# Four-bit gate and up matmuls on unscaled codes, with the scales applied to partial sums

## What was changed

The gate and up weights are kept as bare codes (an exact 16-bit value), with no low part, in a tile of their own; only the down weights are still scaled and split. Each group of 128 inputs then has two matmuls (high and low activations) into a partial sum of its own, so a chunk has 8 partial sums. The scale depends only on the output, which is the partition, and on the group, so it is a scalar per partition. ScalarE writes the first partial of gate and of up, scaled, into an SBUF accumulator; VectorE adds the other six with scale, two at a time, and the norm steps stand between these pairs. The partial sums share a ring of three PSUM banks. SiLU and the product with up read the SBUF accumulators. Code tiles are converted by ScalarE, without a pass of VectorE and GpSimd; their scales come in one small transfer, and only the down tiles load broadcast scales.

```diff
+        w_gu = s.sb("w_gu", [P, JC, 2, W], F16)
+        w_hi, w_lo = s.sb("w_hi", [P, JC, W], F16), s.sb("w_lo", [P, JC, W], F16)
+        NPART = 2 * KC
+        scl16, gu_scl = s.sb("scl16", [P, JC * NPART], F16), s.sb("gu_scl", [P, JC * NPART], F32)
...
-                    sp.wait_ge(val_ready, m - LOADS + 1)
                 cols = slice(m * W, (m + 1) * W)
-
                 sp.dma_start(words[:, b, :], a["fp4_words"][:, cols].unsqueeze(0).broadcast_to([NIB, WPG, W])).then_inc(loaded[b], 16)
-                sp.dma_start(scl[:, b, :], a["fp4_scales"][cols].partition_broadcast(P)).then_inc(loaded[b], 16)
+                if m == 0:
+                    sp.dma_start(scl16[:, :], a["fp4_gu_scales"]).then_inc(gu_in, 16)
+                if is_down(m):
+                    d = m // KINDS
+                    if d >= 2:
+                        sp.wait_ge(val_ready, d - 1)
+                    sp.dma_start(scl[:, d % 2, :], a["fp4_scales"][cols].partition_broadcast(P)).then_inc(scl_loaded[d % 2], 16)
...
+        def decode_act(act, m):
+
+            if m < 2:
+                return
+            k, d = m - 2, (m - 2) // KINDS
+            if is_down(k):
+                act.wait_ge(val_ready, d + 1)
+                act.activation(w_hi[:, d, :], val[:, d % 2, :], ACT.Copy).then_inc(hi_cut, 1)
+            else:
+                act.wait_ge(bits_ready, k + 1)
+                act.activation(w_gu[:, d, k % KINDS, :], as_f16(k), ACT.Copy, scale=2.0 ** 14).then_inc(code_cut, 1)
...
-            if m >= 2:
-                k = m - 2
+            if m >= 2 and is_down(m - 2):
+                k, d = m - 2, (m - 2) // KINDS
                 dve.wait_ge(bits_ready, k + 1)
-                if k >= 2:
-                    dve.wait_ge(hi_cut, k - 1)
-                    dve.wait_ge(lo_cut, k - 1)
-                dve.scalar_tensor_tensor(out=val[:, k % 2, :], in0=as_f16(k), scalar=FS * 2.0 ** 14, in1=scl[:, k % LOADS, :],
+                dve.wait_ge(scl_loaded[d % 2], 16 * (d // 2 + 1))
+                if d >= 2:
+                    dve.wait_ge(hi_cut, d - 1)
+                    dve.wait_ge(lo_cut, d - 1)
+                dve.scalar_tensor_tensor(out=val[:, d % 2, :], in0=as_f16(k), scalar=FS * 2.0 ** 14, in1=scl[:, d % 2, :],
                                          op0=ALU.mult, op1=ALU.mult).then_inc(val_ready, 1)
...
-        g_ps, u_ps = s.ps("gate"), s.ps("up")
-        ln = LayerNormFront(s, x_sb, ident, half, order=by_nibble, spare=g_ps)
+        g_acc, u_acc = s.sb("g_acc", [P, 2, T], F32), s.sb("u_acc", [P, 2, T], F32)
+        part_ps = [s.ps(f"part{k}") for k in range(RINGS)]
+        ln = LayerNormFront(s, x_sb, ident, half, order=by_nibble, spare=part_ps[0])
...
-            def product(out, j, kind):
-
-                for k in range(KC):
-                    hi, lo = (w[:, j, kind, k * P:(k + 1) * P] for w in (w_hi, w_lo))
-                    pe.matmul(out[:, :], hi, ln.hi[:, k, :], start=(k == 0), stop=False)
-                    pe.matmul(out[:, :], hi, ln.lo[:, k, :], start=False, stop=False)
-                    mm = pe.matmul(out[:, :], lo, ln.hi[:, k, :], start=False, stop=(k == KC - 1))
-                return mm
+            def free(i, n):
+                if n % NPART < 2:
+                    pe.wait_ge(ev["started"].sem, ev["started"].upto(i, 2 * (n // NPART) + n % NPART + 1))
+                else:
+                    pe.wait_ge(ev["folded"].sem, ev["folded"].upto(i, (NPART - 2) * (n // NPART) + n % NPART - 1))
+
+            def partial(i, j, kind, k):
+
+                n = j * NPART + 2 * k + kind
+                if n >= RINGS:
+                    free(i, n - RINGS)
+                out, codes = part_ps[n % RINGS], w_gu[:, j, kind, k * P:(k + 1) * P]
+                pe.matmul(out[:, :], codes, ln.hi[:, k, :], start=True, stop=False)
+                pe.matmul(out[:, :], codes, ln.lo[:, k, :], start=False, stop=True).then_inc(ev["part_ready"].sem, 1)
 
             ln.turned.open(pe)
             def trip(i, first, last):
                 ln.wait_parts(pe, i)
-                def decoded(j, kind):
+                pe.wait_ge(ev["folded"].sem, ev["folded"].upto(i, 0))
+                pe.wait_ge(ev["started"].sem, ev["started"].upto(i, 0))
+                for j in range(JC):
                     if first:
-                        pe.wait_ge(hi_cut, KINDS * j + kind + 1)
-                        pe.wait_ge(lo_cut, KINDS * j + kind + 1)
-
-                for j in range(JC):
-                    decoded(j, 0)
-                    pe.wait_ge(ev["silu_ready"].sem, ev["silu_ready"].upto(i, j))
-                    product(g_ps, j, 0).then_inc(ev["gate_ready"].sem, 1)
-                    decoded(j, 1)
-                    pe.wait_ge(ev["h_ready"].sem, ev["h_ready"].upto(i, j))
-                    product(u_ps, j, 1).then_inc(ev["up_ready"].sem, 1)
+                        pe.wait_ge(code_cut, 2 * (j + 1))
+                        if j >= 2:
+                            pe.wait_ge(hi_cut, j - 1)
+                            pe.wait_ge(lo_cut, j - 1)
+                    for k in range(KC):
+                        for kind in range(2):
+                            partial(i, j, kind, k)
                     if 1 <= j < JC - 1:
                         down(i, j - 1)
...
-                decoded(JC - 1, 2)
-                if not last:
-                    pe.wait_ge(ev["silu_ready"].sem, ev["silu_ready"].upto(i))
+                if first:
+                    pe.wait_ge(hi_cut, JC)
+                    pe.wait_ge(lo_cut, JC)
+                if not last:
+                    pe.wait_ge(ev["folded"].sem, ev["folded"].upto(i))
                     ln.transposes(pe, i + 1, range(0, 2))
...
+            def start(i, j):
+                for kind, acc in enumerate((g_acc, u_acc)):
+                    n = j * NPART + kind
+                    act.wait_ge(ev["part_ready"].sem, ev["part_ready"].upto(i, n + 1))
+                    if j >= 2:
+                        if kind:
+                            act.wait_ge(ev["h_ready"].sem, ev["h_ready"].upto(i, j - 1))
+                        else:
+                            act.wait_ge(ev["silu_ready"].sem, ev["silu_ready"].upto(i, j - 1))
+                    act.activation(acc[:, j % 2, :], part_ps[n % RINGS][:, :], ACT.Copy, scale=gu_scl[:, n:n + 1]).then_inc(ev["started"].sem, 1)
+
             def trip(i, first, last):
                 for j in range(JC):
                     if first:
                         decode_between(act, decode_act, j)
-                    act.wait_ge(ev["gate_ready"].sem, ev["gate_ready"].upto(i, j + 1))
+                    start(i, j)
+                    act.wait_ge(ev["folded"].sem, ev["folded"].upto(i, (NPART - 2) * (j + 1) - 1))
                     if j >= 2:
                         act.wait_ge(ev["h_ready"].sem, ev["h_ready"].upto(i, j - 1))
-                    act.activation(silu[:, j % 2, :], g_ps[:, :], ACT.Silu, scale=1.0 / (XS * FS)).then_inc(ev["silu_ready"].sem, 1)
+                    act.activation(silu[:, j % 2, :], g_acc[:, j % 2, :], ACT.Silu, scale=1.0 / XS).then_inc(ev["silu_ready"].sem, 1)
                     act.wait_ge(ev["h_ready"].sem, ev["h_ready"].upto(i, j + 1))
...
+            act.wait_ge(gu_ready, 1)
...
+            def fold(i, j, k, kind):
+                n, acc = j * NPART + 2 * k + kind, (g_acc, u_acc)[kind]
+                dve.wait_ge(ev["part_ready"].sem, ev["part_ready"].upto(i, n + 1))
+                if k == 1:
+                    dve.wait_ge(ev["started"].sem, ev["started"].upto(i, 2 * j + kind + 1))
+                else:
+                    dve.wait_ge(ev["folded"].sem, ev["folded"].upto(i, (NPART - 2) * j + 2 * (k - 2) + kind + 1))
+                dve.scalar_tensor_tensor(out=acc[:, j % 2, :], in0=part_ps[n % RINGS][:, :], scalar=gu_scl[:, n:n + 1], in1=acc[:, j % 2, :],
+                                         op0=ALU.mult, op1=ALU.add).then_inc(ev["folded"].sem, 1)
...
+                    between = []
                     for _ in range(1 if j == BEHIND else 2):
                         if behind and j != BEHIND + 1:
-                            behind.pop(0)()
+                            between.append(behind.pop(0))
                     if ahead and j >= AHEAD and j != AHEAD + TT + 1:
-                        ahead.pop(0)()
+                        between.append(ahead.pop(0))
+                    for k in range(1, KC):
+                        for kind in range(2):
+                            fold(i, j, k, kind)
+                        if k < KC - 1 and between:
+                            between.pop(0)()
+                    while between:
+                        between.pop(0)()
                     dve.wait_ge(ev["silu_ready"].sem, ev["silu_ready"].upto(i, j + 1))
-                    dve.wait_ge(ev["up_ready"].sem, ev["up_ready"].upto(i, j + 1))
+                    dve.wait_ge(ev["folded"].sem, ev["folded"].upto(i, (NPART - 2) * (j + 1)))
```

(72 more changed lines are left out.)

## The program it belongs to

```python
nib = w[:, :, None] >> shifts & jnp.uint32(15)
vals = _FP4_LUT[nib.astype(jnp.int32)].reshape(out_f, in_p * 8)   # 0, 0.5, 1, 1.5, 2, 3, 4, 6 and negatives
s_full = jnp.repeat(scales_f16.astype(jnp.float32).T, group_size, axis=1)   # one scale per output and 128 inputs
return vals * s_full
...
h = _silu(gate) * up            # gate, up: x (512 wide) times W_gate_up, 2 * 1408 outputs
y = h @ W_down.T                # 1408 to 512
```

## Where the time went without the edit

| what | value |
|---|---|
| median of 3 runs | 3931.2 us (3930.75 to 3951.88) |
| the profiled execution's own time | 3944.44 us |
| its span | 3942.4 us |
| TensorE busy | 3214.7 us, 82% |
| VectorE busy | 2150.2 us, 55% |
| ScalarE busy | 1105.9 us, 28% |
| GpSimd busy | 960.5 us, 24% |
| mean granted TensorE clock | 0.889 of 2.4 GHz |
| first and last gate matmul on x high | 3207.5 and 3917.1 us from the start |

### Profiler output for the unedited kernel

How to read it: one execution, slowest core, us unless ns; L and a number is a source line. 1 busy time by engine, 2 the same in 40 slices (tenths; PEclk the granted TensorE clock), 3 DMA queues, 4 the chain that set the end, 5 groups by cost and what they waited for, 6 DMA issues and landing times. The chain is left out here.

```text
span 3942.4 us, 71784 instructions
## 1 busy us (share of the span) xinstructions
PE 3214.7 (82%) x28992; PEld 1884.8 (48%) x28992; DVE 2150.2 (55%) x4235; ACT 1105.9 (28%) x2096; POOL 960.5 (24%) x772
## 2 busy tenths in 40 slices
PE   4889788897988744999984877877787769999998
PEld 2676666666776731444432333333343324444443
DVE  5444645546554336888885566566656565333232
ACT  3123121232322114333332332233233322111121
POOL 0011211112111114777771111111111123111111
PEclk9889898998999655999997888988898879999999
DMA  2000000000000023000001000000000032000000
GB/s 86 7 12 2 33 31 6 33 2 33 23 2 22 13 73 119 1 0 0 0 1 62 1 1 1 1 1 1 1 1 1 1 76 57 11 21 11 11 11 22
DMA packets 40859, 78.10 MB, mean 20 GB/s; under 512 B 4104, under 2 KB 8968, under 8 KB 40584
## 3 DMA queue, kind: packets, MB, share of 16 engines
q1 hardware_dynamic: 40584, 74.06, 5.8%
HBM read 57.27 MB, written 16.78 MB: 19 GB/s over the span
## 5 line engine op out<-in xcount | busy, mean ns | idle before, releaser
L2159 DVE TENSOR_REDUCE ra_mx<-ra_s 128x1 f32<-128x128 f32 (+3 forms) x512 | 227.4, 485 | 108.2 <-PE ra_s L1928 102.6
L2542 DVE SCALAR_TENSOR_TENSOR fp_h<-fp_up,fp_silu 128x512 f32<-128x512 f32 x88 | 60.9, 692 | 396.1 <-issue 196.6
L1171 DVE SCALAR_TENSOR_TENSOR da_acc<-da_b,da_taps,da_acc 128x511 f32<-128x511 f32 (+2 forms) x216 | 161.6, 748 | 146.6 <-ACT da_acc L892 141.5
L2066 ACT ACTIVATE ra_prob<-ra_t 128x512 f32<-128x512 f32 (+3 forms) x512 | 196.7, 439 | 157.3 <-PE ra_t L1953 153.3
L2498 POOL TENSOR_TENSOR fp_h_lo<-fp_h,fp_h_hi 128x512 f16<-128x512 f32 x88 | 108.0, 1228 | 516.7 <-ACT fp_h_hi L2474 516.7
L1535 PE MATMUL tf_y<-tf_w,tf_h_hi 128*128 128x512 bf16 x512 | 194.7, 380 | 25.1 <-DVE tf_h_lo L1656 25.1
L1925 PE MATMUL ra_s<-ra_kT,ra_qT 64*128 64x128 f16 (+3 forms) x512 | 94.0, 363 | 136.2 <-DVE ra_mx L2159 126.3
L1611 POOL TENSOR_TENSOR tf_sq<-tf_h 128x512 f32<-128x512 f32 x120 | 177.8, 1482 | 80.7 <-DVE tf_h L1651 79.6
L1556 PE MATMUL tf_z<-tf_xT_hi,tf_w 128*128 128x512 f16 x512 | 195.2, 381 | 1.4 <-DVE tf_xT_lo L231 1.4
L1557 PE MATMUL tf_z<-tf_xT_lo,tf_w 128*128 128x512 f16 x512 | 195.1, 381 | 0.0
L1536 PE MATMUL tf_y<-tf_w,tf_h_lo 128*128 128x512 bf16 x512 | 194.0, 379 | 0.0
(11 more groups left out here) (373 smaller groups left out, 8320.4 us busy)
## 6 DMA issues: line engine op xcount, KB each, us to landing
fp_words<-fp_words SPq DMA_DIRECT2D x33, 256.0 KB
da_x_in<-x SPq DMA_DIRECT2D x8, 1024.0 KB, 5.3
da_x_res<-x SPq DMA_DIRECT2D x8, 1024.0 KB, 5.2
mixed<-da_x_res SPq DMA_DIRECT2D x8, 1024.0 KB, 4.3
io_x<-mixed SPq DMA_DIRECT2D x8, 1024.0 KB, 13.2
out<-io_x SPq DMA_DIRECT2D x8, 1024.0 KB, 4.3
fp_scl<-fp_scales SPq DMA_DIRECT2D x33, 128.0 KB
tq_stage<-W_fc_T SPq DMA_DIRECT2D x16, 256.0 KB, 6.9
```

Source lines behind the costliest of these rows:

```text
L1171: dve.scalar_tensor_tensor(out=ac, in0=B[bank][:, 0:T - back], scalar=taps[:, n, TAPS - 1 - back:TAPS - back], in1=ac, op0=ALU.mult, op1=A ...
L2066: act.activation(wedge(j, e, k), t_ps[step(j, k, e) % RING][:, k * P:T], ACT.Exp, scale=SCORE_SCALE).then_inc(ev["exp_done"].sem, 1)
L2159: dve.reduce_max(mx[:, j % 2, t, e:e + 1], s_ps[e][:, 0:(t + 1) * P], AX).then_inc(ev["mx_ready"].sem, 1)
```

## Timing with the edit

New time over old: 1.0112, so slower.

| | before | after |
|---|---|---|
| median, runs | 3933.96 us (3930.75 to 3951.88, 4 runs) | 3981.76 us (3979.94 to 3983.51, 4 runs) |
| ratio to before | 1 | 1.0112, interval 1.0081 to 1.0143 |
| span of the profiled execution | 3942.4 us | 3977.8 us |
| TensorE busy, instructions | 3214.7 us, 28992 | 3126.3 us, 28288 |
| VectorE busy | 2150.2 us | 2465.4 us |

What follows compares the result with a forecast made beforehand. TensorE bounds the kernel before; after, a closed loop of VectorE and ScalarE does. Seven sequences lose about 30 us, the first about 25: +55 us, of which smaller scale transfers may return a few; 3985 us, range 3945 to 4040.

Steps and rivals of the forecast that it cites:

- TensorE as the bound before, at 87 us a sequence: Changed stage, kernel before: TensorE always busy outside the first sequence; 412 matmuls and transposes of 0.21 us, about 87 us.
- Folds of 0.66 us, as 748 ns records that overlap by 0.09 us: VectorE, each chunk: six added scaled sums, counted at 0.66 us each because successive operations overlap; 4.0 us for six.
- The loop through VectorE and ScalarE, 6.05 us a chunk plus norm steps: Each chunk after the change: start 0.65, folds 4.05, product 0.7, rounding 0.65 us; norm steps add some 15 us a sequence.
- the sequence's end: End of each sequence: two down products, transposes and four copies of y, hidden by nothing, add about 9 us.
- the forecast of 91: One sequence after the change: eleven chunks 81.5 us plus about 9 us at its end, 91 us against 87.
- The ring: Three PSUM banks for partial sums: left out of the sum; might overlap better than counted, letting TensorE set the pace.
- its way to the other side: Better overlap lets TensorE set the pace: seven sequences save about 9 us each, 3890 us; faster by over 1%: chance 0.10.
- The first sequence, +25 us: First sequence: 44 us of folds against 16 us of scale products saved, code copies before each start; about 25 us more.
- "a few": Smaller scale transfers may return a few microseconds of the +55 us sum.
- Seven sequences at +4 us: about 30 us: Sequences after the first: 91 us each against 87, so all seven together lose about 30 us.
- 55 was forecast: Sum over all eight sequences: seven lose about 30 us, the first about 25 us, together +55 us.
- No lower clock: TensorE after the change keeps a duty near 75%, so no lower clock was counted.

## Review

### Why the prediction was right, and which step of it was mis-sized

**The main cause.** The kernel became slower (3981.76 against 3933.96 us) because the six folds per chunk on VectorE (a fold adds one scaled partial sum to the accumulator), in series with ScalarE's rounding of h and its start of the next chunk, and tied to a ring of three banks, cost more than the eight matmuls saved. The saving was real: with the third matmul alone left out of the kernel before, a sequence took 68.2 us in place of 87.2, and the kernel 3801.09 us. With the folds and their loops it took 91.3 us. So 23 us a sequence came back. With four of the six folds and their partial sums left out of the changed kernel (and half of the group scales with them), and the same 28 matmuls and three banks, a sequence took 72.2 us: these folds, with the bank exchanges that belong to them, account for 19 of the 23 us. Not all of it was work: a fourth bank and the start put before the rounding, with all six folds kept, took 9.4 us a sequence away.

**TensorE as the bound before, at 87 us a sequence.** Right: 87.2 us, busy throughout. One matmul was counted at 80 us over 380, 0.21 us. The Trainium skill, "TensorE: Matmul & The Clock Gate", Part 1, gives back-to-back matmuls of 512 columns about 0.216 us each at full clock. By that figure, as an estimate, 88 matmuls are 19.0 us, and the run without them measured 19.0 less.

**Folds of 0.66 us, as 748 ns records that overlap by 0.09 us.** Right: 745 ns each and starts 0.66 us apart. The Trainium skill, "VectorE: DVE Perf Modes", section "The TRN2 errata", has 691 ns for a 32-bit addition of two tensors of 512 columns; the product of h, 0.69 us, agrees with it, while the fold, which reads PSUM and a scalar per partition, takes 0.745 us here.

**The loop through VectorE and ScalarE, 6.05 us a chunk plus norm steps.** Right in kind: in the trace of after, VectorE sits idle 1.27 us behind a product while ScalarE rounds and starts. With a fourth bank, where this loop alone sets the pace, a chunk with two short norm steps of 0.45 us took 7.12 us from product to product, so 6.2 without them, and the last chunk, which has none, 6.21. The loop was about 0.16 us longer than its sum, for the product also waits for the SiLU after the last fold of the gate. Rounding and start together took 1.24 us, where 1.3 was counted. The norm steps and the sequence's end were counted too dear (0.73 us for a normalisation, where 1.15 was counted), for with the fourth bank a sequence took 88.9 us and not 91. That the changed kernel's 91.3 us met the forecast of 91 is therefore in part luck: this excess stood in for the ring.

**The ring.** The prediction's sum left out the ring and named it only in its way to the other side. It was a second loop of nearly the same length: a fourth bank alone brought 2.4 us a sequence, the start before the rounding alone 0.2 us, both 9.4 us. With both the kernel took 3910.4 us, 0.8% under the one before. The way to the other side thus exists, but needs both edits, and the change had neither.

**The first sequence, +25 us: the mis-sized term.** It cost 11.8 us. The folds and the fewer scale products were counted well enough (44 us less 16, so 28 us more work of VectorE; its busy time rose by 29.0, from 70.8 to 99.8 us). What was waved off as "a few" microseconds is what failed: before, VectorE's shift of the packed words waited 25.4 us in all for the broadcast of the scales, and after, its waits for transfers in that stretch were 0.2 us (kernel before, then after; total, times and longest wait):

```profile
DVE fp_moved L2362 <- DMA fp_scl<-fp_scales: 25.4, 20, 2.2
...
DVE fp_moved L2384 <- DMA fp_words<-fp_words: 0.2, 1, 0.2
```

New waits of VectorE, above all 10.5 us for ScalarE's starts, took the place of a part of it, so that its idle time fell from 39.1 to 21.9 us. So 29.0 us more work met 17.2 us less idling, and the difference is the 11.8 us. This is read from the two traces; no run changed the transfers alone.

**Seven sequences at +4 us: about 30 us.** Six of them gave 25.4 us and the last, which has no next sequence to normalise, gained 1.8 us. In all the last layer cost 35.4 us where 55 was forecast. The median moved by 47.8 us, so that the total (3985 us predicted, 3981.76 measured) fits more closely than its terms do, and that is luck.

**No lower clock.** Wrong in the first sequence, right in its price for the others. In the first sequence the mean granted clock was 0.94 before and 0.84 after. Before, TensorE kept the full 2.4 GHz from 3236 us on; after, it fell back to 1.2 GHz several times. Here it had worked 6.6 of the 12 us before such a fall (the first three lines are of the kernel after, the last of the kernel before; the number behind the five busy times is the granted clock, as a share of 2.4 GHz):

```profile
3266.00:3272.00 6.00, 2.90 (x12) 0.94 (x13) 4.88 (x10) 1.78 (x3) 2.12 (x2) 1.00 0.48 114
3272.00:3278.00 6.00, 3.72 (x18) 1.47 (x15) 5.67 (x10) 2.62 (x5) 1.16 (x1) 0.99 0.34 84
3278.00:3284.00 6.00, 5.06 (x12) 1.71 (x13) 4.64 (x7) 2.09 (x4) 1.16 (x1) 0.50 0.42 109
...
3278.00:3284.00 6.00, 5.67 (x27) 2.63 (x28) 4.68 (x8) 2.08 (x4) 3.70 (x3) 1.00 0.52 135
```

The time lost by it seems small, for in all of that sequence VectorE waited 3.1 us for partial sums and ScalarE 0.3 us; no run isolated it. In the later sequences of the changed kernel with a next one the clock was 0.98 or 1.00, and they took 91.3 us at 1.00 and 91.3 to 91.6 us at 0.98. Elsewhere a short fall did cost time: with the start before the rounding two sequences took 92.8 and 94.4 us, at 0.98 and 0.96, against 91.1 at 1.00, and with four folds left out some took 73.9 us at 0.98 against 72.2 at 1.00.

### What to carry to other kernels

Work taken off the engine that sets the pace is worth its full time only until the next loop; before moving a multiplication from TensorE into the evacuation of partial sums, count the evacuations and follow one buffer and one chunk around through every engine, including the order in which an engine does two unrelated jobs. When two loops have about the same length, an edit to one alone shows little: a fourth bank and a new order brought 2.4 and 0.2 us a sequence alone and 9.4 together. If the new work replaces a transfer, take that transfer's wait out of the sum by its own row. Look at the granted clock as well: here TensorE, busy almost without a break before, got gaps, and its clock fell behind some of them.

### What the runs showed of the hardware that was not expected

Some VectorE operations between SBUF tiles took about twice their time or more when they fell on a GpSimd operation. In the trace of before, the four normalisations of a sequence took 1.15 us on average, two of them 1.56 us and two 0.73. The first of these lines is a GpSimd subtraction that usually takes 1.16 us; it runs beside the second line, a normalisation:

```profile
3542.09 1.47 POOL L2498 TENSOR_TENSOR fp_h_lo<-fp_h,fp_h_hi 128x512 f16<-128x512 f32 x1 [6.30 <-ACT fp_h_hi L2474]
...
3542.46 1.56 DVE L196 TENSOR_SCALAR fp_ln_x<-io_x,fp_ln_mv,fp_ln_rs 128x512 f32 x1
```

A tiny addition of 128x4 elements behaved the same way, 1.12 us beside a GpSimd subtraction, ending within 0.01 us of it, and 0.16 us in the kernel after, where it fell elsewhere:

```profile
3503.25 1.16 POOL L2498 TENSOR_TENSOR fp_h_lo<-fp_h,fp_h_hi 128x512 f16<-128x512 f32 x1 [4.09 <-ACT fp_h_hi L2474]
...
3503.30 1.12 DVE L2520 TENSOR_TENSOR fp_po_ve<-fp_po_ve,fp_mean 128x4 f32<-128x4 f32 x1
```

With the start put before the rounding, VectorE was busy 70.9 us a sequence for the same instructions that took 67.7 us in the changed kernel: two of four normalisations took 1.2 us again, and two residual additions 1.29 in place of 0.68. Not every operation is hit: the row statistics took 0.69 us beside the subtraction as alone, and the folds, which read PSUM, kept their 0.70 to 0.76 us throughout. That the overlap is the cause was read from the traces; no run isolated it.
